# Sampling matmuls over all 128 rows of the array, one pixel row each, with the projected image held zero-padded in a ring

## What was changed

Sampling works on four pixel rows (a quad) at a time. One matmul takes one pixel row (28 columns of weights) and all 128 rows of the array, and its result goes to one of four groups of 32 PSUM partitions. `z` gets a dimension of 4 groups: group g holds data only on the 32 partitions of its image and block, and zeros elsewhere, so that one matmul gives all four. Its rows live in a ring of five parts of seven rows and a halo; ScalarE writes a part to `zs`, and DMA puts it in its place. A result has five rows per tap where it had six. `weigh` works on three taps at a time (six units per band), `total` on a quad. The results of each pair go to DRAM and come back at the end. In a slot the sampling now stands beside the offset taps, and the spreads beside the projection or the convolution.

```diff
-RPS = BAND // 2
+QROWS, LANE = 4, 32
+QUADS = BAND // QROWS
...
-SPAN = 6
+SPAN = 5
+TROW = 3
+UNITS = 3
...
-ZROWS, ZPAD = H + 6, 3
 ZG = 7
+ZSLOTS = 5
+ZHALO = 4
+ZROWS = ZSLOTS * ZG + ZHALO
...
-SPREAD_AT = {1: 0, 2: 1, 3: 2, 4: 3, 7: 4}
-DIST_AT = {1: 0, 2: 1, 3: 2, 4: 3, 7: 4}
-ROW_CLAMP_AT, OFFSETS_AT, OFFSET_HIGH_AT, TURN_AT = 1, 4, 7, 6
+SAMPLE_AT = {0: 0, 1: 1, 2: 2, 4: 3, 5: 4, 6: 5}
+SPREAD_AT = {1: 0, 3: 1, 4: 2, 5: 3, 7: 4}
+DIST_AT = {1: 0, 3: 1, 4: 2, 5: 3, 7: 4}
+ROW_CLAMP_AT, OFFSETS_AT, OFFSET_HIGH_AT, TURN_AT = 1, 5, 7, 6
...
+def z_part(q, j):
+
+    return (ZGROUPS + 1) * q + 1 + j
+
+
+def z_row(q, row):
+
+    return ZG * (z_part(q, row // ZG) % ZSLOTS) + row % ZG
+
+
+def z_writes(m):
+
+    return 2 if m % ZSLOTS == 0 else 1
+
+
+def z_landed(m, odd):
+
+    return 64 * sum(z_writes(n) for n in range(1, m + 1) if n % 2 == odd)
+
+
+def z_last_step(m):
+
+    q, j = divmod(m, ZGROUPS + 1)
+    return BANDS * q + (0 if j == 0 else min(BANDS - 1, (ZG * (j - 1) + ZG + 2) // BAND))
...
-        z = sb("z", [128, TAPS, OWN, ZROWS])
+        zs = sb("zs", [128, 2, ZG * KO])
+        zero = sb("zero", [128, ZG * KO])
+        z = sb("z", [128, 4, ZROWS, KO])
...
+            def spread_blocks(m, part):
+                at = ZG * (m % ZSLOTS)
+                if m >= ZSLOTS:
+                    sp.wait_ge(s["v_pe"], UNITS * QUADS * (z_last_step(m - ZSLOTS) + 1))
+                for i in range(2):
+                    for blk in range(2):
+                        lo = 64 * i + 32 * blk
+                        for to, rows in ((at, ZG), (ZSLOTS * ZG, ZHALO))[0:z_writes(m)]:
+                            sp.dma_start(z[lo:lo + 32, 2 * blk + i, to:to + rows, :].rearrange("p r m -> p (r m)"),
+                                         part[lo:lo + 32, 0:rows * KO]).then_inc(z_ld[m % 2], 16)
+
+            def projected(q, j):
+                n = ZGROUPS * q + j
+                sp.wait_ge(s["z_a"], n + 1)
+                if n == 0:
+                    sp.wait_ge(s["zeroed_p"], 4)
+                spread_blocks(z_part(q, j), zs[:, n % 2, :])
+                if j == ZGROUPS - 1:
+                    spread_blocks(z_part(q, ZGROUPS), zero[:, :])
...
+                if (q, b) == (KEPT, 0):
+                    sp.wait_ge(s["cv_pe"], BANDS * PAIRS)
+                    sp.wait_ge(s["x1_st"], 32 * YCH * (KEPT + 1))
+                    x1_back(*X1_SPLIT, s["fx_ld"])
+                if (q, b) == (KEPT + 1, 0):
+                    sp.wait_ge(s["nrm2"], CHUNKS * (KEPT + 1))
+                    sp.wait_ge(s["b_hi"], 2 * CHUNKS * (KEPT + 1))
+                    sp.wait_ge(s["y_st"], 16 * KEPT)
+                    y_back(0, KEPT, s["fx_ld"])
+                if b == 2 and is_pair(q - 1) and q - 1 < KEPT:
+                    sp.wait_ge(s["ysb_a"], 2 * q)
+                    sp.dma_start(y_d[q - 1], ysb[:, (q - 1) % FQ, :]).then_inc(s["y_st"], 16)
...
+            def turned_to(quad):
+                return Ob[:, QPX * quad:QPX * quad + QPX].rearrange("p (b i m) -> p b i m", b=2, i=2)
+
             def turn_offsets(g):
                 pe.wait_ge(s["om_v"], g + 1)
-                for rp in range(RPS):
-                    for blk in range(2):
-                        last = mm(Ob[64 * blk:64 * blk + 64, 64 * rp:64 * rp + 64].rearrange("p (i m) -> p i m", i=2)[:, :, 0:CH],
-                                  om[:, PXB * rp:PXB * rp + 64], offsets_of(blk), start=True, stop=True)
+                for quad in range(QUADS):
+                    last = mm(turned_to(quad)[:, :, :, 0:CH],
+                              om[:, QROWS * quad:QROWS * quad + QROWS, :].rearrange("p r w -> p (r w)"),
+                              ident[:, :].rearrange("p (i b m) -> p b i m", i=2, b=2)[:, :, :, 0:CH], start=True, stop=True)
                 last.then_inc(s["pt_pe"], 1)
...
-            def sample(q, b, rp, half):
+            def sample(q, b, unit):
                 g = BANDS * q + b
-                n = 2 * (RPS * g + rp)
-                if rp + half == 0:
+                n = UNITS * QUADS * g + unit
+                quad, t = divmod(unit, UNITS)
+                if unit == 0:
                     pe.wait_ge(s["xw_a"], len(TAP_PAIRS) * (g + 1))
-                    pe.wait_ge(s["z_a"], ZGROUPS * q + z_need(b))
-                if n + half == 0:
+                    there = z_part(q, z_need(b) - (b < BANDS - 1))
+                    for odd in range(2):
+                        pe.wait_ge(z_ld[odd], z_landed(there, odd))
+                if n == 0:
                     pe.wait_ge(s["sig_a"], 12)
                     pe.wait_ge(s["zeroed"], 4)
-                if n + half == 2:
+                if n == 2:
                     pe.wait_ge(s["res_v"], 2 * BANDS)
-                if half == 0 and n >= 4:
-                    pe.wait_ge(s["prod_v"], n - 2)
-                for k in range(*HALVES[half]):
-                    row = BAND * b + 2 * rp + tap(k)[0] - 2 + ZPAD
-                    for i in range(2):
-                        for blk in range(2):
-                            at = 64 * i + 32 * blk
-                            dst = Vs[(n + i) % 4][64 * blk:64 * blk + PXB, 0:TAPS * SPAN * OWN]
-                            last = mm(dst.rearrange("p (o k r) -> p o k r", o=OWN, k=TAPS)[:, :, k, :],
-                                      xw[at:at + BC, g % 2, k, PXB * rp:PXB * rp + PXB],
-                                      z[at:at + BC, k, :, row:row + SPAN], start=True, stop=True)
-                        if k == TAPS - 1:
-                            last.then_inc(s["v_pe"], 1)
+                if n >= 4:
+                    pe.wait_ge(s["prod_v"], n - 3)
+                for k in range(TROW):
+                    for j in range(QROWS):
+                        r = QROWS * quad + j
+                        row = z_row(q, BAND * b + r + t - 1 - 2)
+                        dst = Vs[n % 4][LANE * j:LANE * j + BLK, 0:4 * OWN * TROW * SPAN]
+                        m = TROW * t + k
+                        last = mm(dst.rearrange("p (g o k r) -> p g o k r", g=4, o=OWN, k=TROW)[:, :, :, k, :],
+                                  xw[:, g % 2, m, BLK * r:BLK * r + BLK],
+                                  z[:, :, row:row + SPAN, OWN * m:OWN * m + OWN].rearrange("p g r o -> p g o r"),
+                                  start=True, stop=True)
+                last.then_inc(s["v_pe"], 1)
...
-                for h in range(2 * RPS):
-                    if g1 is not None and h in SPREAD_AT:
-                        spread(g1, SPREAD_AT[h])
-                    if is_pair(q):
-                        sample(q, b, h // 2, h % 2)
+                for h in range(SLOTS):
+                    if is_pair(q) and h in SAMPLE_AT and h != 5:
+                        sample(q, b, SAMPLE_AT[h])
+                    if g2 is not None:
+                        for k in OFF_TAPS[h]:
+                            offset_tap(g2, k)
                     if g1 is not None:
+                        if h in SPREAD_AT and h != 5:
+                            spread(g1, SPREAD_AT[h])
                         if h in Z_AT:
                             for j in z_groups(g1)[Z_AT.index(h):Z_AT.index(h) + 1]:
                                 project(g1 // BANDS, j)
-                    if g2 is not None:
-                        for k in OFF_TAPS[h]:
-                            offset_tap(g2, k)
...
+                    if h == 5:
+                        if g1 is not None:
+                            spread(g1, SPREAD_AT[h])
+                        if is_pair(q):
+                            sample(q, b, SAMPLE_AT[h])
...
             def projected(q, j):
                 n = ZGROUPS * q + j
                 act.wait_ge(s["z_pe"], n + 1)
-                if n == 0:
-                    act.wait_ge(s["zeroed_p"], 4)
-                if q:
-                    act.wait_ge(s["v_pe"], 2 * RPS * (BANDS * (q - 1) + min(BANDS - 1, (ZG * j + ZG + 2) // BAND) + 1))
-                at = ZPAD + ZG * j
-                f(z[:, :, :, at:at + ZG].rearrange("p k o r -> p (k o) r"),
-                  Zp[:, 0:ZG * KO].rearrange("p (r m) -> p m r", r=ZG), ACT.Copy,
-                  scale=1.0 / WSCALE2).then_inc(s["z_a"], 1)
+                if n >= 2:
+                    m = z_part(*divmod(n - 2, ZGROUPS))
+                    act.wait_ge(z_ld[m % 2], z_landed(m, m % 2))
+                f(zs[:, n % 2, :], Zp[:, 0:ZG * KO], ACT.Copy, scale=1.0 / WSCALE2).then_inc(s["z_a"], 1)
...
-            def weigh(q, b, rp, i):
+            def weigh(q, b, unit):
                 g = BANDS * q + b
-                n = RPS * g + rp
-                u = 2 * n + i
-                if i == 0:
-                    if rp == 0:
-                        dve.wait_ge(s["wy_p"], g + 1)
-                    if n >= 2:
-                        dve.wait_ge(s["y_v"], n - 1)
-                m = TAPS * SPAN
+                u = UNITS * QUADS * g + unit
+                quad, t = divmod(unit, UNITS)
```

(196 more changed lines are left out.)

113 lines of the change are left out of this document (48 added, 65 removed).

## What the kernel has to compute

```python
# x: (32, 64, 56, 56)
x = x + _L0_conv_ref(_gn(x), ...)       # 3x3 conv with per-image weights
x = x + _L1_conv_ref(_gn(x), ...)       # deformable 3x3 conv, batch norm, relu

# _L1_conv_ref:
om = conv(x, w_off) + b_off             # 27 channels
dy, dx, m = om[:, :9], om[:, 9:18], sigmoid(om[:, 18:])
py = dy + row + ky
px = dx + column + kx
sampled = bilinear(x, py, px) * m       # per tap, 0 outside of the image
y = einsum('nckhw,ock->nohw', sampled, w) + b
y = relu(batch_norm(y))                 # statistics over images and pixels
```

## Baseline

| | |
|---|---|
| time, three runs | 1765.18 us median (1757.27 to 1765.72) |
| profiled execution: its own time, its span | 1769.61 us, 1767.8 us |
| spans of the 8 cores | 1737.0 to 1767.8 us |
| busy: PE, PEld, DVE, ACT, POOL | 1576.0, 1123.0, 1476.7, 1262.8, 801.7 us |
| PE instructions | 50342 matmul records, 50342 weight loads |
| chain that ended last, by engine | PE 77%, issue 10%, DVE 6%, ACT 5% |
| chain, by line | Vs L586 29%, Cv L494 16%, Ob L525 12%, Db L563 8%, Zp L540 4%, Ob L551 3% |
| granted clock of TensorE | 0.953 (of 2.4 GHz) |
| DMA | 139.40 MB, mean 79 GB/s |

### Its profile

How to read it: one execution, slowest core, us unless ns; L and a number is a source line. 1 busy time by engine, 2 the same in 40 slices (tenths; PEclk the granted TensorE clock), 3 DMA queues, 4 the chain that set the end, 5 groups by cost and what they waited for, 6 DMA issues and landing times.

```text
span 1767.8 us, 111665 instructions; the slowest of 8 cores (1737.0 to 1767.8 us)
## 1 busy us (share of the span) xinstructions
PE 1576.0 (89%) x50342; PEld 1123.0 (64%) x50342; DVE 1476.7 (84%) x2635; ACT 1262.8 (71%) x2168; POOL 801.7 (45%) x713
## 2 busy tenths in 40 slices
PE   3779989999998999999898999999999899998873
PEld 2446667666666766666666766667666666666652
DVE  5548888898889898998888888898998888888765
ACT  4377767777777777787777777777777778667643
POOL 6264445445444444554454454445545445434320
PEclk9879999999999999999899999999999999999885
DMA  5133232322323232232323223232322322221132
GB/s 162 41 98 96 65 91 67 100 60 74 92 62 99 65 105 55 75 102 65 90 67 104 54 77 95 66 100 67 104 62 82 87 68 68 71 56 55 43 77 89
DMA packets 113399, 139.40 MB, mean 79 GB/s; under 512 B 27345, under 2 KB 101521, under 8 KB 110869
## 3 DMA queue, kind: packets, MB, share of 16 engines
q1 hardware_dynamic: 112917, 132.19, 27.1%
HBM read 30.27 MB, written 44.96 MB: 43 GB/s over the span
## 4 chain that ended last, share of the span: by engine, by line
PE 77%; issue 10%; DVE 6%; ACT 5%; POOL 1%; DMA 1%; DVEq 0%; POOLq 0%; ACTq 0%
PE Vs L586 29%; PE Cv L494 16%; PE Ob L525 12%; PE Db L563 8%; PE Zp L540 4%; PE Ob L551 3%; PE Cv L467 2%; DVE prod L1032 2%; ACT dist L790 1%; ACT bsp L740 1%; PE Cv L456 1%; POOL oh L1264 1%; DVE st L895 1%; ACT asp L734 1%; PE Vs L494 1%
## 5 line engine op out<-in xcount | busy, mean ns | idle before, releaser
L586 PE MATMUL Vs<-z,xw 32*56 32x48 f32 x32256 | 648.5, 217 | 69.4 <-issue 62.3
L586 PEld LDWEIGHTS Vs<-z,xw 32*56 32x56 f32 x32256 | 527.1, 130 | 266.8 <-issue 216.0
L1032 DVE TENSOR_TENSOR prod<-Vs,wy 120x432 f32<-120x432 f32 x896 | 508.0, 597 | 120.1 <-PE Vs L586 119.1
L1041 DVE TENSOR_REDUCE yp<-prod 120x16 f32<-120x864 f32 x448 | 470.9, 1051 | 11.6
L790 ACT ACTIVATE dist<-Db 128x448 f32<-128x448 f32 (+1 forms) x560 | 281.3, 502 | 220.8 <-PE Db L563 218.7
L494 PE MATMUL Cv<-asp,dw 128*64 128x448 f16 x2520 | 353.5, 372 | 16.7 <-DVE xa L968 4.2
L798 ACT ACTIVATE xw<-dist 128x448 f32<-128x448 f32 (+1 forms) x560 | 302.5, 540 | 17.8
L1254 POOL TENSOR_TENSOR bsp<-xn,bsp 64x896 f16<-64x896 f32 x128 | 232.9, 1820 | 161.5 <-ACT bsp L740 159.0
L1243 POOL TENSOR_TENSOR asp<-xn,asp 64x784 f16<-64x784 f32 x128 | 207.8, 1624 | 140.2 <-ACT asp L734 134.2
L1274 POOL TENSOR_TENSOR wy<-rel 120x432 f32<-120x432 f32 x112 | 101.8, 909 | 372.3 <-DVE rel L1019 199.8
L525 PE MATMUL Ob<-bsp,woff 128*32 128x224 f16 x5376 | 229.3, 268 | 21.4 <-issue 21.1
(11 more groups left out here) (137 smaller groups left out, 1607.7 us busy)
## 6 DMA issues: line engine op xcount, KB each, us to landing
bwin<-bsp SPq DMA_DIRECT2D x448, 66.0 KB, 2.1
awin<-asp SPq DMA_DIRECT2D x448, 58.0 KB, 2.2
xa<-in_x SPq DMA_DIRECT2D x16, 1568.0 KB, 7.6
x<-xn SPq DMA_DIRECT2D x64, 392.0 KB, 3.7
offsets<-om SPq DMA_DIRECT2D x112, 112.0 KB
x_own<-xa SPq DMA_DIRECT2D x128, 24.5 KB
xa<-x_own SPq DMA_DIRECT2D x4, 784.0 KB, 11.5
out<-last_mem SPq DMA_DIRECT2D x8, 392.0 KB, 4.1
```

Of the source, the lines that this page charges most:

```text
L586: last = mm(dst.rearrange("p (o k r) -> p o k r", o=OWN, k=TAPS)[:, :, k, :], xw[at:at + BC, g % 2, k, PXB * rp:PXB * rp + PXB], z[at:at + ...
L1032: v.tensor_tensor(prod[:, n % 2, i, :, :], Vs[u % 4][0:PXP, 0:m * OWN].rearrange("p (o m) -> p o m", o=OWN), wy[:, g % 2, 2 * rp + i, :, : ...
L1041: v.tensor_reduce(yp[:, q % 2, RPS * b + rp, :, :], prod[:, n % 2, :, :, :], AX.X, ALU.add)\
```

## Timing with the edit

The kernel now needs 30.4% more time.

| | before | after |
|---|---|---|
| time | 1765.45 us (four runs) | 2299.57 us (2298.19 to 2304.92) |
| ratio, 95% interval | | 1.3042 (1.2995 to 1.3089) |
| profiled execution: its own time, its span | 1769.61, 1767.8 us | 2304.92, 2303.2 us |

The account below looks back on a forecast made before the run. TensorE was taken to bound the bands. 112 bands times about -0.3 us, less 30 us of issue gaps and 10 us of waits, gave -74 us: about 1690 us, between 1600 and 1800.

Parts of the forecast that it names:

- TensorE bounds the bands, VectorE releases little of the chain: Whole kernel: TensorE carries 77% of the chain of waits, about 14.4 us per band; VectorE is busy 84% but releases little.
- With the overlap of the offset taps a sampling record costs 38 to 44 ns, 5.5 to 6.3 us per band: Sampling on TensorE: 144 records of 160 columns, overlapping as offset matmuls do, cost 0.6 to 1.4 us more per band.
- Slower if the strided rows don't overlap beyond a factor of 2.2: Sampling's fp32 rows on four column tiles: 60 ns per record, 8.7 us per band, about 1960 us; slower given 0.26.
- Eleven fewer changes of tile shape, from 22, save 1.1 to 1.6 us per band: TensorE's order within a band: reordering halves tile shape changes, some 22 to 11, each worth roughly 0.1 to 0.15 us.
- Fewer issue gaps, 20 to 40 us: TensorE's instruction issue, 10% of the chain: a third fewer PE instructions shrink these gaps by 20 to 40 us.
- The offsets are turned in 0.1 us less: Transposes of the offsets on TensorE: two matmuls in place of eight save 0.1 us per band.
- VectorE: six products of about 650 ns and two sums of about 1650: Weighting and summing on VectorE: 7.2 for 9.0 us per band, not the bound, removing perhaps 10 us of waits.
- About -0.3 us per band in all: Net of the per-band changes in sampling, tile shape changes and turning the offsets, taken over 112 bands.
- The projected rows pass by DMA off the path: Transfers of projected rows into z: issued half a band ahead, so expected to stay off the chain; no time given.

## Afterwards

### Why the prediction was wrong

The main cause: the projected image lies with its 72 tap-and-channel values innermost, so a sampling matmul that takes its rows innermost steps 288 bytes from each moving element to the next. Two runs held `z` at a constant and differed in that order alone: with runs of five neighbouring floats, and the number of columns, the weights and the PSUM writes as they were, the kernel took 1809.74 us instead of 2297.26, and 24 sampling records took 1.06 us instead of 1.85. That is 488 of the 534 us.

In the Trainium skill, the page "SBUF — State Buffer", in "Specifications (TRN2)", gives SBUF lines of 16 bytes, and says that at least two accesses have to hit a line for full bandwidth. By that rule, the trace agrees: with no two neighbours in a line a record went at 74 ns, with runs of five at 39 ns, close to a factor of two. No other step was tried, so the runs show what this order costs and not that lines are the reason. The same page says in "Door 1: The DMA port swizzle" that any non-contiguous PSUM access slows matmuls significantly; here it did not show, since writing 160 results in one run in place of runs of five left the kernel at 2299.15 us against 2299.57, while the reads set the pace.

Step by step (the step of the prediction in a few words, then what was measured):

- *TensorE bounds the bands, VectorE releases little of the chain.* Right: 77% of the chain before, 91% after.
- *With the overlap of the offset taps a sampling record costs 38 to 44 ns, 5.5 to 6.3 us per band.* This is the step that failed. The overlap was taken from fp16 matmuls that read runs of 28 neighbours, and carried to fp32 rows with no two neighbours, at no price for the step. Measured: 78 ns and 11.05 us per band, so 6.2 us more than before the change and not 0.6 to 1.4. For reads in runs the figure was right: in runs of five, a record took 42 to 44 ns.
- *Slower if the strided rows don't overlap beyond a factor of 2.2: 60 ns, 1960 us.* It named the right operand and the right outcome, but its size was a guess, and too small: 74 to 78 ns, a factor of 1.7 to 1.8 on the 133 ns that the prediction gave a record alone. Whether each strided stream is slow by itself or four at once are was not measured, since no run had fewer than four.
- *Eleven fewer changes of tile shape, from 22, save 1.1 to 1.6 us per band.* Too large. Counted in the traces from 400 to 1500 us, the kernel before has 19.8 changes per band and the changed one 12.9, seven fewer. TensorE's busy time outside of sampling fell from 927.5 us (1576.0 less 648.5) to 901.2 (2163.2 less 1262.0), 0.23 us per band, in which the dearer turn of the offsets is included. The new order alone, in the kernel before, took away 1.4 changes per band and 19 us of TensorE's busy time, and the kernel took 1777.47 us against 1764.94.
- *Fewer issue gaps, 20 to 40 us.* The gaps shrank by more than forecast: from 10% of 1768 us (177) to 2% of 2303 (46), and 4% of 1808 (72) with the reads in runs.
- *The offsets are turned in 0.1 us less.* Wrong in sign: two matmuls of 108 columns on the whole array, four records, took 0.62 to 0.63 us in the chain, where sixteen records of 54 columns on two column tiles had taken 0.46.
- *VectorE: six products of about 650 ns and two sums of about 1650.* Right: 654 and 1653 ns. It was off the path, and the time saved there is now idle.
- *About -0.3 us per band in all.* The prediction's own terms, taken at their middles (1.0, -1.35 and -0.1), give -0.45; the 17 us between them decide nothing.
- *The projected rows pass by DMA off the path.* Right in effect: with the transfers taken out too, the kernel with reads in runs of five went only from a ratio of 1.020 to 1.016 against the kernel before.

So the sum would have failed in its sign even with the read order right. With reads in runs of five the kernel took 1809.74 us against 1774.69 of the kernel before, one execution each; without the transfers it was 1793.7 against 1764.94. By the shares of the chain, sampling was 66 us more (32% of 1808 against 29% of 1768), the issue gaps 105 us less and TensorE's other work also less, but ScalarE's part of the chain grew from 5% to 13%, about 147 us, and that of the transfers and their queue from 1% to 6%; taking the transfers out left ScalarE at 14%. ScalarE's own busy time was the same (1262.8 and 1257.4 us), so it is when its results are wanted that changed. The later spreads alone don't seem to do it: in the kernel before, the new order of the slots took ScalarE only from 5% to 6%, and VectorE from 6% to 14%. Whether the longer batches of sampling, or the new places of spreads and sampling among the slots, make these waits stays open.

### What to carry to other kernels

Cost a matmul by how its moving operand lies in SBUF as well as by its columns: look up what is innermost, and take the price from a row of the profile that reads in the same way, in the same type. If an operand is to be moved into a new layout anyway, choose the one in which each matmul reads runs of neighbours. What that costs on the write side is not in the 1809.74 us, for there `z` was a constant and its transfers still moved contiguous rows. Another way wasn't tried either: to leave `z` as it lies and take its eight channels innermost, in runs of eight, with the steps on the PSUM side. Its price is open, since of the writes only runs of five and one run of 160 were compared. When work is moved or grouped on the bounding engine, ask which wait stands directly behind it, since that wait can take what was saved.

### What the runs showed of the hardware

- Four fp32 column tiles over all 128 rows worked side by side: 160 columns in runs of five took 39 ns for each further record, 4 x 39 / 160 = 0.98 ns, or 2.3 clocks, for a column on its tile.
- With 288 bytes between neighbouring elements the same records took 74 ns, 4.4 clocks for a column. With 80 columns instead of 160, two batches took 1.90 instead of 3.64 us.
- The pattern of the PSUM write, runs of five with gaps or one run of 160, changed nothing (3.64 us for two batches in both), with reads 288 bytes apart that set the pace.
- The Trainium skill, "TensorEngine Tiling (Array Packing)", in "Key Properties", says that a change of the tiling mode drains TensorE. With 18.4 changes of shape per band in place of 19.8, by the order of the slots alone, TensorE was busy for 1557.2 us in place of 1576.0; the kernel's time did not follow (1777.47 us against 1764.94). No run here shows the drain of one change by itself.
